# Output projection queued 30 steps after its loads, its weights loaded in two parts, and new rates for the matmuls between attention steps

### What is the reference?

```python
x = layernorm(x + attention(x))
x = layernorm(x + ffn(x))

# attention: 24 heads of 64 in three tiers (4, 8, 12 heads), causal
Q, K, V = x @ W_Q, x @ W_K, x @ W_V            # block upper triangular weights
# tiers 0 and 1: K and V get a low-rank term from the higher input channels
attn = softmax(where(causal, Q @ K.T / 8, -1e30))
out = concat(attn @ V) @ W_O                   # block upper triangular too

# ffn: 2048 -> 8192 -> 2048
h = silu(x @ w_gate) * (x @ w_up)
h = h with the two largest magnitudes of every four kept
out = h @ w_down
```

### What was edited?

The output projection's atoms no longer enter the queue at the moment when their attention outputs begin to load. They enter 30 steps later, through a queue called `later`, which is emptied at once when the attention steps are over. The weights W_O are loaded in two transfers: columns 0 to 11264 after tile 6's last Q projection (they lie where tier 2's Q weights lay), and the rest after tile 6's last V projection; before, all 17408 columns went in one transfer at the latter point. The rate at which atoms are placed goes from 2.97 to 3.3 a step while tier 2's projection lasts, and from 2.75 to 2.3 a step after it.

```diff
-def schedule(rate1=2.97, rate2=2.75, bonus=4.0):
+def schedule(rate1=3.3, rate2=2.3, bonus=4.0):
...
+    later = deque()
...
             obq.popleft()
             emit("obload", s)
-            base.extend(("wo", s, fm) for fm in range(16 if s < 3 else 8))
-            if s < 3:
-                base.extend((("sum", s), ("ssq", s)))
+            later.append((now[0] + 30, s))
...
+        if it == ("Q", 6, 5):
+            emit("woload", 0)
...
             if tt == 6:
-                emit("woload")
+                emit("woload", 1)
...
+    def output(force=False):
+        while later and (force or later[0][0] <= now[0]):
+            s = later.popleft()[1]
+            base.extend(("wo", s, fm) for fm in range(16 if s < 3 else 8))
+            if s < 3:
+                base.extend((("sum", s), ("ssq", s)))
...
         late()
+        output()
         rate = rate1 if ("V", 7, 7) not in done else rate2
...
     while ("wo", 3, 7) not in done:
         now[0] += 1
         row()
+        output(True)
         pump(8.0)
...
             if j == 0 and fm == 0:
-                t.wait_ge(d_wo, 16)
+                t.wait_ge(d_wo, 32)
                 t.wait_ge(d_ob[s], 16)
...
             elif what == "woload":
-                p.wait_ge(s_pg, ev_item(("V", 6, 7)))
-                p.dma_start(out=A(wo_o, 17408), in_=wo).then_inc(d_wo, 16)
+                c0, c1 = ((0, WO_OFF[6]), (WO_OFF[6], 17408))[k[0]]
+                p.wait_ge(s_pg, ev_item((("Q", 6, 5), ("V", 6, 7))[k[0]]))
+                p.dma_start(out=A(wo_o + c0, c1 - c0), in_=wo[:, c0:c1]).then_inc(d_wo, 16)
```

### What does the profiler show before the change?

One profiled execution on the slowest core, in us unless ns is written; L12 is line 12 of the kernel. 1 busy time (PEld: TensorE's weight loads), 2 busy tenths in 40 slices (PEclk: granted clock), 3 DMA queues, 4 the chain that ended last, 5 costly groups with the idle time before them and its releaser, 6 DMA issues.

```text
span 4553.7 us, 51917 instructions; the slowest of 8 cores (4512.1 to 4553.7 us)
## 1 busy us (share of the span) xinstructions
PE 4248.3 (93%) x20240; PEld 1813.2 (40%) x20240; DVE 1191.0 (26%) x1819; ACT 1067.3 (23%) x1057; POOL 220.9 (5%) x419
## 2 busy tenths in 40 slices
PE   7699999997869997999999999999999999999994
PEld 3233333333323332444444444444444444444442
DVE  3232222223213543322222220001442222220004
ACT  0006666665546673000000000000000000000000
POOL 0000000000000000000000000000000000000000
PEclk9899999999989998999999999999999999999997
DMA  9952213124441232544444444444554444444442
GB/s 161 165 139 58 57 44 64 52 43 98 105 114 68 75 101 42 97 74 78 75 79 75 78 76 74 74 74 107 112 115 75 78 75 79 75 79 74 74 74 88
DMA packets 126682, 380.73 MB, mean 84 GB/s; under 512 B 10160, under 2 KB 60400, under 8 KB 119536
## 3 DMA queue, kind: packets, MB, share of 16 engines
q0 software_dynamic: 59824, 257.19, 33.8%
q1 hardware_dynamic: 66624, 120.22, 8.1%
HBM read 575.75 MB, written 58.79 MB: 139 GB/s over the span
## 4 chain that ended last, share of the span: by engine, by line
PE 90%; DMA 4%; DVE 2%; ACT 2%; issue 2%; another core or an unknown queue 1%; POOL 0%; DVEq 0%; SPq 0%; ACTq 0%; POOLq 0%
PE ps L903 39%; PE ps L926 19%; PE ps L584 7%; PE ps L607 6%; PE ps L570 5%; PE ps L603 4%; PE ps L621 3%; ACT ar L642 1%; PE ps L444 1%; PE ps L461 1%; DMA ar<-vspill 1%; DMA ar<-ospill 1%; DMA ar<-w1k 1%; PE ps L437 1%
## 5 line engine op out<-in xcount | busy, mean ns | idle before, releaser
L903 PE MATMUL ps<-ar 128*128 128x512 bf16 x8192 | 1770.3, 379 | 5.1 <-DVE ar L970 4.4
L903 PEld LDWEIGHTS ps<-ar 128*128 128x128 bf16 x8192 | 801.8, 98 | 973.4 <-issue 8.6
L642 ACT ACTIVATE ar<-ps 128x1024 bf16<-128x1024 f32 x816 | 823.3, 1025 | 500.3 <-PE ps L570 499.7
L926 PE MATMUL ps<-ar 128*128 128x512 bf16 x4096 | 888.9, 379 | 0.0
L950 ACT ACTIVATE ar<-ps 128x1024 bf16<-128x1024 f32 x128 | 131.1, 1025 | 2064.8 <-PE ps L903 2064.7
L926 PEld LDWEIGHTS ps<-ar 128*128 128x128 bf16 x4096 | 400.8, 98 | 483.3
L584 PE MATMUL ps<-ar 128*65 128x512 bf16 (+3 forms) x1920 | 493.3, 351 | 61.7 <-DVE ar L702 58.7
L1005 DVE TENSOR_TENSOR ar<-ps,ar 128x1024 bf16<-128x1024 f32 x128 | 156.7, 1224 | 1208.5 <-PE ps L903 1208.5
L570 PE MATMUL ps<-ar 64*128 64x512 bf16 (+3 forms) x1920 | 321.7, 356 | 29.0 <-DMA ar<-vspill 26.1
L607 PE MATMUL ps<-ar 128*128 128x512 bf16 x1152 | 312.4, 387 | 10.7 <-DVE ar L711 4.9
L584 PEld LDWEIGHTS ps<-ar 128*65 128x65 bf16 x1920 | 199.1, 112 | 249.4 <-issue 111.4
(11 more groups left out here) (90 smaller groups left out, 1607.7 us busy)
## 6 DMA issues: line engine op xcount, KB each, us to landing
ar<-wg POOLq DMA_DIRECT2D x128, 512.0 KB, 5.4
ar<-wu POOLq DMA_DIRECT2D x128, 512.0 KB, 5.4
ar<-wd POOLq DMA_DIRECT2D x128, 512.0 KB, 5.5
ar<-xb POOLq DMA_DIRECT2D x17, 2048.0 KB, 19.4
outT<-ar SPq DMA_DIRECT2D x32, 512.0 KB, 3.3
vspill<-ar SPq DMA_DIRECT2D x16, 780.0 KB, 19.9
ar<-vspill SPq DMA_DIRECT2D x12, 1040.0 KB, 9.5
kspill<-ar SPq DMA_DIRECT2D x16, 768.0 KB, 4.3
```

The costliest lines, as they stand in the source:

```text
L642: a.activation(eslot(n), banks(2 * (n % 2), 2), AF.Exp, scale=0.125).then_inc(s_exp, 1)
L903: mm = t.matmul(bank(b + 2 * w + th), wslot(p + w)[:, kc * 128:(kc + 1) * 128], x1f(blk, kc)[:, th * 512:(th + 1) * 512], start=(kc == 0), ...
L926: mm = t.matmul(bank(b + th), wslot(p)[:, kk * 128:(kk + 1) * 128], hslot(blk, k)[:, th * 512:(th + 1) * 512], start=(j == 0 and kk == 0), ...
```

### How long did it take before?

| what | value |
| --- | --- |
| time, median of 3 runs | 4557.91 us (4540.05 to 4576.42) |
| profiled execution: time | 4555.39 us |
| profiled execution: span of the slowest core (core 4) | 4553.7 us |
| spans of the 8 cores | 4512.1 to 4553.7 us |
| TensorE matmul busy | 4248.3 us (93% of the span) |
| ScalarE busy | 1067.3 us (23%) |
| VectorE busy | 1191.0 us (26%) |
| feed-forward matmuls, L903 and L926 | 1770.3 us and 888.9 us |

### What happened to the run time?

The kernel now needs 1.1% less time.

The changed kernel takes 0.989 of the time of the kernel before (95% interval 0.9855 to 0.9925), about 50 us less: 4509.1 and 4501.77 us against 4540.05 to 4576.42 us. The profiled execution took 4509.1 us, with core 7 the slowest at 4507.5 us; the cores ran from 4470.6 to 4507.5 us, against 4512.1 to 4553.7 us before.

A forecast was written before the change was run, and what follows sets the result against it. The prediction took TensorE to bound the attention stage, standing still for data where the change acts. Its terms, 27 + 17 + 12 + 6 - 9, gave 53 us less: 4505 us, from 4468 to 4540 us.

The forecast's parts named there:

- The first wait: Wait for attention outputs when tier 2's projection ends, 40.1 us: 30 steps hide some 27 us, leaving 13.
- The second wait: Wait for attention outputs near the end of attention, 18.8 us: atoms go behind the last steps, taking off 17.
- The values' wait of 15.3 us: Values' load beside the whole weight transfer: both weight transfers now come 50 to 100 steps earlier, taking off 12 us.
- The first weight transfer on the short units: Falls on units of 5 steps, where each load has only about 8 us to land: 9 us against.
- The clock: After the long wait, 0.73 over 50 us, worth about 13 us; a shorter wait gives back half, 6.
- The strongest way to the other side: Six short units wait about 10 us each at a lowered clock: about 4575 us; slower by over 1%: 4%.

### Why the prediction came out right, and which of its terms did not

**The main cause.** The kernel is about 50 us faster, at 0.989 of its time, because the output projection's matmuls no longer stand at the head of TensorE's fixed order while their inputs are still being loaded. Before, the median core stood 37.1 us when tier 2's projection ended and 18.1 us near the end of the attention stage; both waits are gone. With the delay of 30 steps put alone into the kernel before, the time falls to 0.9904 and the attention stage by 47.2 us; with the rates and the two transfers but no delay, the time is 1.0005.

The prediction was 4505 us, 53 us less than before, with 57% for faster by over 1%. Its terms, against the attention stage of the median core (49.8 us shorter):

- **The first wait, 27 us off it and 13 left.** 25.2 us net, near it, though not by the steps as priced. The 27 us were 30 steps of 0.9 us; with the delay alone the 30 steps took 30.4 us, and 9.1 us of wait were left. In the whole change 11.9 us are left, not where the prediction put them: the output projection waits for nothing, but the next unit's values come late, since the sync engine stood 26.5 us on one issue behind its store, the load of attention outputs and the residual loads. It had stood there in the kernel before too, for 23.3 to 31.6 us, hidden under TensorE's own wait. With the residual loads held back by some 14 steps that issue took 0.61 us and the wait was gone. The Trainium skill says in "DMA: Bandwidth & Descriptors", section "Issuing engines are not separate DMA queues", that DMAs started from the scalar, sync or gpsimd engine run on the same 16 DMA engines and interleave. This trace agrees: GpSimd's two loads decided how long the sync engine's issue took.
- **The second wait, 17 us.** Right: the median of 18.1 us went whole. The stretch from the last values to the first feed-forward matmul grew from a median of 38.6 to 43.0 us, but that is no loss: 40 matmuls of the output projection now run there that ran before it.
- **The values' wait of 15.3 us at step 516, 12 off.** Right in size: the median was 14.3 us and it is gone. It is not the split's alone: the rates alone remove it as well, because they too move the weights ahead of that load.
- **The first weight transfer on the short units, 9 us against.** This is the step that failed. After the change the waits there are 8.8 us, but before they already were 7.7 us, from the x load of tile 7 that fell on the same units; they are in the 26.1 us of values' waits, of which the prediction took only the longest. So the change adds 1 us. The 9 us are the cost against a better choice: with the weights in one transfer and all else of the change, that wait is gone and the stage is 10.5 us shorter.
- **The clock, 6 us back.** Near in size, on a basis that was wrong. The prediction priced a clock of 0.73 over 50 us at 13 us, but TensorE stood for 17.8 of these 50 us, where a low clock costs nothing. After the wait of 40.1 us the clock was 0.50 for 4.2 us of work, 0.70 for the next 8 and 1.00 from 1380 to 1400 us, which by our estimate from these figures is 4 to 5 us. TensorE's busy time in the stage, for the same matmuls, went from 1300.7 to 1297.3 us on core 7, 3.4 us, and by 5.8 us in the median of the six cores of each kernel whose matmul records are complete (1298.0 and 1292.2 us). The lowest clock of a 50 us stretch around the first wait rose from 0.73 to 0.91. The Trainium skill, "TensorE: Matmul & The Clock Gate", section "What's actually happening", has the low state as the default from which activity releases the engine; the trace agrees, with four matmuls in 1.06 us right after a wait of 14.9 us and in 0.60 us before it.
- **Not in the sum: a wait for ScalarE.** Before, TensorE waited 4.3 us near the end of the stage for ScalarE's row of reciprocals; that is hidden now under the matmuls moved there. All its waits for such rows went from 6.1 to 1.9 us in the median, 4 us less.
- **Not in the sum: small gaps.** Outside the waits for loads and for these rows, TensorE's idle time in the stage grew from a median of 85.7 to 99.1 us, 13 us more, which the prediction put at nothing. With the new rates alone it is 94.8 us, with the delay alone 90.0, with the weights in two transfers alone 85.7: 9 us of it are the rates', 4 the delay's. Most of the rates' share stands before the values' matmuls (61.7 us in the page before, 69.5 after, mostly until VectorE had masked the exps; 60.3 to 63.7 us on all cores with the delay alone and 68.5 to 70.9 with the rates alone). The number of steps that have no other matmuls between them doesn't explain them: the delay alone takes it from 64 to 79 without these gaps, the rates alone to 82 with them. How the rates open them was not tested.

The terms as measured add to 25 + 18 + 14 - 1 + 4 - 13 = 47 us and 3 to 6 us for the clock, 50 to 53 us, against 49.8 us of the stage; they are medians of different executions, and the cores differ by up to 20 us. The strongest way to the other side, six short units of 10 us each, did not come: one unit waited, for 8.4 to 12.5 us. By the prediction's own terms it was no loss either: 60 us of waits against gains of 62 us leave the time where it was, and the 4575 us asked for some 19 us more from the clock, for which it named no row.

The sum was right to 3 us because errors of opposite sign met in it, which is luck. On one side stand the 9 us counted against the change that are 1, the 4 us of the reciprocal row, and 3 us more from the second wait and the values' wait; on the other the small gaps (13 us), the first wait (2) and up to 3 of the clock.

The parts don't add. Rates alone shorten the stage by 10.9 us, the split alone by 17.6, both without the delay lengthen it by 9.7, and on top of the delay both together bring 2.6, less than the cores of one kernel differ by: that they help there at all is not shown.

### What carries over to other kernels?

On an engine that works through a fixed order, the step at which an item enters the order should lie behind its load by the load's own time: 30 steps that had to be done anyway, 30 us of work, covered most of a load that had cost 37 us of standing. Then look at what the same burst of transfers does to the next small load, and at engines that stood unseen under the wait that is taken away; holding back the big transfers that aren't needed first emptied the queue here, though it gained only 4.5 us of the stage. A transfer moved away from one tight place should be checked against the next one: the first part of the weights met the shortest units, and leaving it whole was 10.5 us better at the new rates.

### What did the runs show of the hardware?

A DMA issue on the sync engine, 0.37 us in the median, took 21.4 to 33.4 us when a 780 KB store, a load of 1536 KB of attention outputs and two residual loads of 2048 KB each were in flight. It did so once on every core of the seven kernels that start all these together when tier 2's projection ends, the kernel before among them. An engine that only issues can so become the one that is late, and no busy row shows it: it appears as a piece of the chain and in that engine's timeline alone. With the two residual loads held back the same issue took 0.61 us.

Two parts of a change that each shortened the attention stage alone, by 10.9 and 17.6 us, lengthened it together by 9.7 us (times of 0.9971, whose interval reaches 1.0006, 0.9968, and together 1.0005): both removed the same wait, and only together did they put the first weight transfer onto the short units.
